# Decoder block on one core: attention output copied earlier, third products moved behind the transposes, query loads ahead of stores, DMA accumulations one per unit, Wo parts spread over the output steps

## The diff under test

Six edits. ScalarE copies the output of unit u-1 right after the normalisation of unit u, ahead of the high parts of the later narrow jobs, the first steps and the copy of P1. TensorE waits for that copy only before the third chunk of the transposes. The third job of a unit runs after the transposes, and VectorE then reads the second job at the end of the same unit. SyncE issues the query load of unit u+2 ahead of the stores of a turned head, except where the stores are those that the load reads. GpSimd issues the three accumulations of a group in three successive units, those of the last group partly within the dense steps. Of the 32 pieces of Wo, 20 in place of 16 go early, and the other 12 go one to a dense step from step 2 to 13, in place of two to a step from 2 to 9, in the order w00, w10, w01, w11.

```diff
@@ -88,7 +88,8 @@
 PAIRS = 8
 FIRST_STEPS = 2 * PAIRS
 STEP_AT = {(u, p): 2 * n + p for n, u in enumerate(range(UNITS + 1 - PAIRS, UNITS + 1)) for p in (0, 1)}
-EARLY = 2 * PAIRS
+EARLY = 2 * PAIRS + PAIRS // 2
+WO_PIECES = [(n, q) for n in (0, 1, 3, 2) for q in range(PAIRS)]
 O_STORES = {(0, 0): ("A00", "S2", "S3", "S4"), (1, 0): ("S1",), (0, 1): ("A01",), (1, 1): ("N11",)}
 
 
@@ -384,6 +385,10 @@
     def panel_of(kind, head):
         return NARROW_HEADS.index((kind, head - head % 2))
 
+
+    def turning_job(u):
+        return 7 * panel_of("q", 4 * (u // 8) + u % 4) + 5 + batch_of(u) if u >= 8 else None
+
     def steps_of(u):
         return [STEP_AT[u, p] for p in (0, 1) if (u, p) in STEP_AT]
 
@@ -520,8 +525,8 @@
                          .rearrange("(k p) c -> p k c", p=P)).then_inc(arrived[q // 4], 16)
 
         def load_wo_early(n):
-            which, q = n // PAIRS, n % PAIRS
-            if n % PAIRS == 0:
+            which, q = WO_PIECES[n]
+            if q == 0:
                 sp.wait_ge(job_done, JOBS - (4, 1, 3, 0)[which])
             if which == 0:
                 load_wo(w00, 0, 0, w00_in, q)
@@ -552,7 +557,9 @@
                 sp.wait_ge(oa_lo, s - 1)
             name = {"P2": "A01", "P3": "S4", "P6": "S2", "P7": "S3", "P5": "S1", "P4": "N11"}[OUT[m]]
             if q == 0 and name[0] == "S":
-                sp.wait_ge(s_added[name], 16 * {"S1": 4, "S2": 8, "S3": 4, "S4": 12}[name])
+                sp.wait_ge(s_added[name], 16 * {"S1": 3, "S2": 7, "S3": 4, "S4": 10}[name])
+            elif q == PAIRS - 2 and name in ("S1", "S2", "S4"):
+                sp.wait_ge(s_added[name], 16 * {"S1": 4, "S2": 8, "S4": 12}[name])
             elif q == 0:
                 for n in ((58, 59) if name == "A01" else (62, 63)):
                     sp.wait_ge(o_kept[n % 2], o_count(n))
@@ -603,9 +610,12 @@
 
         early = 0
         for u in range(1, UNITS):
+            tight = u + 2 < UNITS and (u - 1, 0) in JOB_AT and JOB_AT[u - 1, 0] == turning_job(u + 2)
+            if u + 2 < UNITS and not tight:
+                load_q(u + 2)
             if (u - 1, 0) in JOB_AT:
                 keep_turned(JOB_AT[u - 1, 0])
-            if u + 2 < UNITS:
+            if tight:
                 load_q(u + 2)
             if u % 4 == 1 and half_of(u) + 1 < HALVES:
                 load_kv(half_of(u) + 1)
@@ -632,9 +642,8 @@
             load_wo_early(n)
         for s in range(2, STEPS):
             load_step(s)
-            if s < 2 + PAIRS:
-                load_wo_early(2 * PAIRS + s - 2)
-                load_wo_early(3 * PAIRS + s - 2)
+            if EARLY + s - 2 < len(WO_PIECES):
+                load_wo_early(EARLY + s - 2)
             for t in {10: (0, 1), 11: (2, 3), 14: (4,), 16: (5,), 18: (6,), 20: (7,)}.get(s, ()):
                 sp.dma_start(resid[:, t, :], x_t[t]).then_inc(x_in[t], 16)
             if s == 4 * PAIRS - 4:
@@ -766,17 +775,14 @@
                                 in_=o_dram[source][k:k + 4].rearrange("k p c -> (k p) c"),
                                 accum_op=ALU.add, max_dma_last_dim=8192).then_inc(s_added[name], 16)
 
-        def accumulate_negated(g):
-            for n in (8 * g + 6, 8 * g + 7):
-                pool.wait_ge(o_kept[n % 2], o_count(n))
+        def accumulate_negated(g, n):
+            if n == 0:
+                for v in (8 * g + 6, 8 * g + 7):
+                    pool.wait_ge(o_kept[v % 2], o_count(v))
             if g < 4:
-                accumulate("S2", "S1", g, g)
-                accumulate("S3", "S1", g, g)
-                accumulate("S4", "S1", g, g)
+                accumulate(("S2", "S3", "S4")[n], "S1", g, g)
             else:
-                accumulate("S4", "N11", g, 4 + 2 * (g - 4) + 1)
-                accumulate("S2", "N11", g, g)
-                accumulate("S1", "N11", g, g - 4)
+                accumulate(("S4", "S2", "S1")[n], "N11", g, (4 + 2 * (g - 4) + 1, g, g - 4)[n])
 
         def accumulate_plain(g):
             for n in (8 * g + 2, 8 * g + 3):
@@ -838,11 +844,15 @@
                 narrow_sums(j)
             for f in steps_of(u + 1):
                 first_low(f)
-            if u % 8 == 2 and u >= 8:
-                accumulate_negated(u // 8 - 1)
+            if 2 <= u % 8 <= 4 and u >= 8:
+                accumulate_negated(u // 8 - 1, u % 8 - 2)
             if u % 8 == 6 and u >= 32:
                 accumulate_plain(u // 8)
-        accumulate_negated(GROUPS - 1)
+        accumulate_negated(GROUPS - 1, 0)
+        pool.wait_ge(step_done, 4)
+        accumulate_negated(GROUPS - 1, 1)
+        pool.wait_ge(step_done, 2 * PAIRS)
+        accumulate_negated(GROUPS - 1, 2)
 
     @block.scalar
     def _(act):
@@ -1032,6 +1042,8 @@
                 narrow_high(j)
             exps(u)
             normalise_wide(u)
+            if u > 0:
+                keep_out(u - 1)
             for j in jobs_of(u + 1)[1:]:
                 narrow_high(j)
             if (u + 1, 0) in STEP_AT:
@@ -1040,8 +1052,6 @@
                 keep_job(JOB_AT[u, 0])
             if (u, 0) in STEP_AT:
                 keep_first(STEP_AT[u, 0])
-            if u > 0:
-                keep_out(u - 1)
             if u % 4 == 2 and half_of(u) + 1 < HALVES:
                 k_high(half_of(u) + 1)
                 v_high(half_of(u) + 1)
@@ -1388,9 +1398,10 @@
                 c11(LASTP, 1)
             if u == 1:
                 c01(LASTP, 1)
-            for p in (1, 2):
-                if (u - 1, p) in JOB_AT:
-                    read_job(JOB_AT[u - 1, p])
+            if (u - 1, 2) in JOB_AT:
+                read_job(JOB_AT[u - 1, 2])
+            elif (u - 1, 1) in JOB_AT:
+                read_job(JOB_AT[u - 1, 1])
             if (u, 1) in STEP_AT:
                 first_weight_low(STEP_AT[u, 1])
             normalise(u)
@@ -1398,6 +1409,8 @@
                 c01(LASTP, 0)
             if (u, 0) in JOB_AT:
                 read_job(JOB_AT[u, 0])
+            if (u, 2) in JOB_AT:
+                read_job(JOB_AT[u, 1])
             if (u + 1, 0) in STEP_AT:
                 first_weight_low(STEP_AT[u + 1, 0])
         probs_low(UNITS - 1)
@@ -1514,8 +1527,9 @@
             pe.wait_ge(wide_done, u + 1)
             if u > 0:
                 pe.wait_ge(pT_lo, 3 * u)
-                pe.wait_ge(o_copied, u)
             for c in range(3):
+                if c == 2 and u > 0:
+                    pe.wait_ge(o_copied, u)
                 dst = turned_chunk(turned, mixed, c)
                 for j in CHUNKS[c][1]:
                     for i in range(j, TPB):
@@ -1625,8 +1639,8 @@
             if u > 0:
                 mix(u - 1)
             place(u, 1)
+            turn_probs(u)
             place(u, 2)
-            turn_probs(u)
         place(UNITS, 0)
         place(UNITS, 1)
         mix(UNITS - 1)
```

## What the kernel has to compute

```python
def _L0_attn_ref(hidden_states, Wq, Wk, Wv, Wo):      # 32 heads of 128, 8 key/value heads, S = 512, H = 1024
    q = (hidden_states @ Wq).reshape(B, S, nh, hd).transpose(0, 2, 1, 3)
    k = (hidden_states @ Wk).reshape(B, S, nkv, hd).transpose(0, 2, 1, 3)
    v = (hidden_states @ Wv).reshape(B, S, nkv, hd).transpose(0, 2, 1, 3)
    q = _apply_rope(q, cos, sin); k = _apply_rope(k, cos, sin)
    k = jnp.repeat(k, groups, axis=1); v = jnp.repeat(v, groups, axis=1)
    logits = jnp.einsum('bhqd,bhkd->bhqk', q, k) * scale
    logits = jnp.where(causal[None, None], logits, neg)
    attn = jax.nn.softmax(logits, axis=-1)
    out = jnp.einsum('bhqk,bhkd->bhqd', attn, v)
    return out.transpose(0, 2, 1, 3).reshape(B, S, nh * hd) @ Wo

x = x + _L0_attn_ref(_layernorm(x), Wq, Wk, Wv, Wo)                  # x: (2, 512, 1024) f32
x = x + _L0_xattn_ref(_layernorm(x), ctx, ...)      # both factors fake-quantised, then one product
x = x + _L0_ffn_ref(_layernorm(x), A_w, B_w, Wq_w, keys)  # 64 experts of rank 8, top 16
```

## Where the time went without the edit

| what | value |
|---|---|
| median of 3 runs | 1416.99 us |
| profiled execution | 1417.59 us, span 1415.8 us |
| TensorE busy | 1297.9 us (92%) |
| VectorE, ScalarE, GpSimd busy | 830.5, 771.2, 611.3 us |
| mean granted TensorE clock | 0.966 |
| TensorE busy, 205 to 1000 us | 728.2 of 795 us |
| ScalarE waiting for `oraw` loads, 195 to 1000 us | 36.5 us (22.1 in dense steps, 14.4 in first steps) |
| accumulating DMAs, from issue to landing | 12.6 and 13.8 us median, 1 MB each |

### One profiled run, no edit

The page is one execution under the profiler, slowest core; times in us unless marked ns, Lnnn a source line. Parts: engine busy times, 40 slices in busy tenths (PEclk is TensorE's granted clock), DMA queues, the critical chain, the costliest instruction groups (busy, mean ns, idle before and its releaser), DMA issues. The chain is left out here.

```text
span 1415.8 us, 19913 instructions
## 1 busy us (share of the span) xinstructions
PE 1297.9 (92%) x7025; PEld 1111.4 (78%) x7025; DVE 830.5 (59%) x1805; ACT 771.2 (54%) x1587; POOL 611.3 (43%) x454
## 2 busy tenths in 40 slices
PE   4999998999799998999999978797999998987998
PEld 4879997778678887888888867685888887766777
DVE  7687134354455554555656555353786778787863
ACT  4412246565566775777777767672333355465440
POOL 5676656566477665777776644220000000021000
PEclk9899999999899999999999998898999999999999
DMA  7033144437638548467385756849643385200001
GB/s 252 8 127 120 62 146 159 122 102 181 205 97 206 196 141 254 142 152 196 104 223 146 185 159 214 241 132 290 250 137 117 123 270 188 91 1 16 31 30 45
DMA packets 117122, 207.42 MB, mean 147 GB/s; under 512 B 10128, under 2 KB 51088, under 8 KB 113440
## 3 DMA queue, kind: packets, MB, share of 16 engines
q1 hardware_dynamic: 112992, 176.79, 38.3%
q0 software_dynamic: 4032, 29.36, 10.5%
HBM read 147.40 MB, written 88.08 MB: 166 GB/s over the span
## 5 line engine op out<-in xcount | busy, mean ns | idle before, releaser
L1215 DVE TENSOR_TENSOR pT_lo<-banks,pT_hi 128x512 fp32r<-128x512 f32 (+1 forms) x192 | 104.0, 596 | 234.2 <-ACT pT_hi L953 234.0
L1790 POOL TENSOR_TENSOR resid<-resid,colterm 128x1024 f32<-128x1024 f32 x8 | 19.9, 2493 | 370.8 <-ACT colterm L1847 281.2
L1553 PE MATMUL banks<-xc,nring_hi_b 128*128 128x512 f32 x448 | 148.1, 413 | 20.0 <-DVE n_u L1165 8.0
L1595 PE MATMUL banks<-ob_hi,oa_hi 128*128 128x512 f32 x384 | 152.1, 396 | 12.7 <-DVE ob_lo L1247 12.7
L1595 PE MATMUL banks<-ob_lo,oa_hi 128*128 128x512 f32 x384 | 151.5, 394 | 0.0
L1595 PE MATMUL banks<-ob_hi,oa_lo 128*128 128x512 f32 x384 | 151.1, 393 | 0.0
L1553 PE MATMUL banks<-xc,nring_hi_a 128*128 128x512 f32 x448 | 140.9, 396 | 5.9 <-DVE q_made L1165 5.9
L953 ACT CAST pT_hi<-banks 128x512 fp32r<-128x512 f32 (+1 forms) x192 | 86.8, 523 | 107.3 <-PE banks L1523 107.1
L937 ACT CAST oa_hi<-oraw 128x1024 fp32r<-128x1024 f32 x48 | 50.4, 1049 | 159.6 <-PE banks L1595 136.5
L719 POOL TENSOR_TENSOR q_lo<-q_raw,q_hi 128x512 fp32r<-128x512 f32 x64 | 89.8, 1405 | 107.0 <-ACT q_hi L891 107.0
L1523 PE MATMUL banks<-ident,prob 128*128 128x128 f32 x640 | 85.5, 283 | 30.8 <-ACT o_st L979 29.7
(11 more groups left out here) (245 smaller groups left out, 3480.0 us busy)
## 6 DMA issues: line engine op xcount, KB each, us to landing
q_raw<-qk_dram SPq DMA_DIRECT2D x64, 256.0 KB, 3.5
o_S<-o_st SPq DMA_DIRECT2D x64, 256.0 KB, 3.8
w<-in_L_attn_Wo SPq DMA_DIRECT2D x32, 512.0 KB, 6.4
oraw<-o_S SPq DMA_DIRECT2D x32, 512.0 KB, 3.6
nraw<-in_L_attn_Wq SPq DMA_DIRECT2D x28, 512.0 KB, 5.0
o_S<-o_S POOLq DMA_DIRECT2D x12, 1024.0 KB, 12.6
o_S<-o_N POOLq DMA_DIRECT2D x12, 1024.0 KB, 13.8
resid<-in_x SPq DMA_DIRECT2D x16, 512.0 KB, 5.2
```

The source lines that it names most:

```text
L1215: nc.vector.tensor_tensor(pT[1][:, sl], turned_chunk(turned, mixed, c), as32(pT[0][:, sl]), ALU.subtract).then_inc(pT_lo, 1)
L1553: ins = nc.tensor.matmul(job_bank(j), n_ring(a, j)[:, k * P:(k + 1) * P], xc[:, XI[p], c, k, :], start=(opens and k == 0 and n == 0), stop ...
L1595: ins = nc.tensor.matmul(step_bank(m, t), oa[a][:, s % 2, k, t * P:(t + 1) * P], ob[c][:, s % 2, k, :], start=(q == 0 and k == 0 and i == ...
```

## Timing with the edit

New time over old: 0.9507, so faster.

The changed kernel takes 1346.05 us, the median of 4 runs (1345.15 to 1348.54), against 1416.24 us of the kernel before in the same comparison: ratio 0.9507, 95% interval 0.9485 to 0.953.

A forecast was written before the change was run, and what follows sets the result against it. TensorE was taken as the bound, busy 728 of 795 us between 205 and 1000 us. Terms 20 + 20 + 5 - 6 + 5 = 44 us, discounted to 39, gave 1378 us, range 1360 to 1398.

The forecast's parts named there:

- 20 us for the third jobs: Five units with three jobs: of 25.8 us of narrow jobs held by VectorE, plus transposes between, 20 us should go.
- 20 us for the waits on the output copy: Transposes in the units: about 20 of 29.7 us waiting for ScalarE's output copy should go.
- the clock, taken as 5 us: Matmuls around the gaps: with some ten gaps fewer, a higher granted clock should save another 5 us.
- the granted clock of 0.74: Stretch of the transposes' longest copy wait, 11.4 us: TensorE busy 8.57 of 20 us at clock 0.74.
- the dense steps, taken as a loss of 1 us: Dense steps: 5 us back from fewer Wo pieces per step, against 6 us of new waits.
- 6 us for new waits: Dense steps: last Wo part just ahead of steps 8 and 12, last accumulations overlapping the steps; 6 us lost.
- late query loads: Units: ScalarE waited 22.1 us in four times for query loads before the output copy the transposes needed.
- The discount of 5 us: Whole sum: lowered from 44 to 39 us for stalls that only move to another wait.
- Its case for no gain: Late Wo pieces in steps 8 to 15 and queries colliding with accumulations: 45 us of new waits, time 1425 us.

## Afterwards

### Why the prediction was right in direction and too small

**The main cause.** Two parts of the change carry most of the 70 us. The first is the order of the third jobs. In the five units with three jobs, the third product writes the bank of the first, which VectorE reads late in the unit; with these products put back ahead of the transposes TensorE stood for 16.9 us more in five gaps, and the kernel took 1372.16 us in place of 1346.05. The second is the spacing of the accumulations. With the three 1 MB accumulations of a group started at once again, loads and stores that an engine needed landed late, and the kernel took 1372.95 us. The spreading of the accumulations alone, put into the kernel before, brought it from 1415.75 to 1383.56 us. Taken against the kernel before that ran beside each, the third jobs are worth 28 us, the accumulations 30, the earlier copy with its later wait 8, the Wo loads 7 (each give or take 5 us), and the query load nothing that can be measured; the parts sum to 73 us, about the whole.

**The idle time of the units: the sum was near, its parts were not.** The prediction took 20 us for the third jobs and 20 us for the waits on the output copy, 40 in all; TensorE's idle time in the units fell by 41.1 us, from 59.0 to 17.8. But by the names of the waits 24.5 us went at the narrow jobs (25.8 to 1.3) and all 29.7 us at the copy, and some 13 us came back at the transposes and the first output steps. Two errors nearly cancelled. The mechanism of the third jobs was the stated one: their gaps came to 16.9 us when the order was put back, and much of the rest came with the bursts, as the spreading of the accumulations alone cut the waits at the narrow jobs from 25.8 to 17.7 us.

**The step that failed: the clock, taken as 5 us.** It measured about 20 us. TensorE's busy time fell by 14.5 us in the units and 5.5 us in the dense steps with the same matmuls; 2.9 us more went in the projections ahead of the change and are not counted. The granted clock of the units rose from 0.96 to 0.99, of the steps from 0.98 to 1.00. What one gap costs is seen in the kernel before, in windows of 5 us around its longest wait:

```profile
840.00:845.00 5.00, 1.37 (x10) 1.19 (x8) 2.80 (x11) 3.86 (x12) 2.36 (x3) 1.00 0.57 156
845.00:850.00 5.00, 0.00 (x0) 0.00 (x0) 0.00 (x0) 0.00 (x0) 0.25 (x1) 0.65 0.64 159
850.00:855.00 5.00, 2.20 (x11) 2.23 (x12) 1.81 (x2) 4.23 (x7) 2.80 (x2) 0.50 0.97 262
855.00:860.00 5.00, 5.00 (x24) 4.30 (x24) 4.47 (x14) 3.69 (x12) 1.28 (x1) 0.83 1.04 367
```

The clock falls while TensorE stands, to 0.50, which is 1.2 of 2.4 GHz, and is back only some time after it works again. The ten transposes of the unit, on the timeline of the same kernel, first behind no gap and then behind this one:

```profile
762.90 1.25 PE L1523 MATMUL banks<-ident,prob 128*128 128x128 f32 x10
...
852.80 2.37 PE L1523 MATMUL banks<-ident,prob 128*128 128x128 f32 x10 [11.43 <-ACT o_st L979]
```

The Trainium skill, in "TensorE: Matmul & The Clock Gate", Part 1 on the clock gate, says that an idle TensorE falls to 1.2 GHz and has to be busy again for a while before it gets 2.4 GHz. By that rule the trace agrees: 0.65 and 0.50 in the windows above, and 2.37 us for transposes that else take 1.25.

A gap can thus cost its own length and then the slow work behind it, but the second part is no fixed rate. Over the whole change 50 us of idle time left the two stages and 20 us of busy time went with it, 0.4 us for each. Putting the third jobs back added 17.1 us idle and 7.2 us busy in the units, also 0.4; the accumulations at once 12.0 and 3.8 us there (0.3); the spreading alone took away 18.9 and 4.9 us (0.3); and putting the copy back added 6.8 us idle and no busy time. Gaps of equal length differ too: with the third jobs put back, the pair of matmuls behind one gap of 2.69 us took 0.70 us and the pair behind another 1.19 us. The prediction had the granted clock of 0.74 around the longest gap before it and did not turn it into time: the stages' busy time at a clock of 1.00 could have been read off the stretches without gaps.

**The second step that failed: the dense steps, taken as a loss of 1 us.** They became 14.4 us shorter, 8.9 us idle and 5.5 us busy. The prediction gave them 5 us back and charged 6 us for new waits, of the Wo pieces ahead of steps 8 and 12 and of accumulations among the steps. It had read TensorE's waits only up to 1000 us, 8.9 us; the steps had 12.7 us in all. The new waits hardly came: after the change ScalarE waited 1.8 us for Wo in two times, and TensorE stood idle for 3.9 us of the steps. What was missed is that the bursts of the last group were the larger cost there. With the accumulations at once again the steps took 276.0 us in place of 265.8, since one step load came 12.3 us late for ScalarE; with Wo loaded as before they took 270.7 us, of which 2.9 us are idle time. The prediction had charged the accumulations' move into the steps as a cost, and it was a gain.

**The waits for the copy had mostly another cause.** The prediction held late query loads responsible. The timelines of TensorE and ScalarE in the kernel before show what ScalarE waited for ahead of the three longest of these waits:

```profile
547.36 0.62 ACT L891 CAST q_hi<-q_raw 128x512 fp32r<-128x512 f32 x1 [6.57 <-DMA q_raw<-qk_dram]
553.52 2.37 PE L1523 MATMUL banks<-ident,prob 128*128 128x128 f32 x10 [4.17 <-ACT o_st L979]
...
850.60 0.62 ACT L920 CAST oa_hi<-oraw 128x512 fp32r<-128x512 f32 x1 [5.99 <-DMA oraw<-o_A]
...
904.66 0.62 ACT L920 CAST oa_hi<-oraw 128x512 fp32r<-128x512 f32 x1 [8.38 <-DMA oraw<-o_A]
906.87 2.37 PE L1523 MATMUL banks<-ident,prob 128*128 128x128 f32 x10 [8.36 <-ACT o_st L979]
```

Only the 4.2 us stand behind a query; the 11.4 and 8.4 us, two thirds of the 29.7, stand behind loads of first output steps. The 8.4 us went with the spreading of the accumulations alone. The 11.4 us did not: they stayed at 11.5 us there and came back at 11.4 us in the changed kernel with the copy put back. In the kernel before, SyncE issued that load at 847.76, right after four stores of a turned head for which it had waited 2.2 us on GpSimd, and it could be used 2.8 us later; it was issued late and was not slow. The edit of the copy order takes the copy out from behind it, and the time falls by 8 us only, as other gaps of the same stretch remain. The earlier query load was no part of the cure: without it the kernel took 1346.8 us.

**The discount of 5 us** for stalls that only move to another wait named a real effect and was too small for it: some 13 us moved in the units. It did not help, since what went there had been taken too small as well. Put together, 41 us idle in the units, 9 us idle in the steps and 20 us of clock are the 70 us, against 40 less 5, -1 and 5. So of the 31 us that the prediction of 39 us lacked, 15 are the clock, 10 the idle time of the steps and 6 the units. Its case for no gain, 45 us of new waits, ends by its own sum at 1423 and not 1425 us; nothing of that size was seen.

### What to carry to other kernels

When TensorE has many short gaps, price each at its length and the slow work behind it, and take the second from the trace: compare the same group of matmuls behind a gap and far from one, at several gaps, as they differ. Large transfers that nobody waits for are worth starting one at a time: here three at once delayed a query, an output store or a step load, depending on the order of the rest, and 30 us were won by spacing alone. Summing a change from single waits shows which are cured, but a wait counts only with the idle time of its whole stretch; and what ended a wait has to be followed one engine further, to what that engine had itself waited for.

### What the hardware showed that was not expected

The same bytes cost less when spaced. An accumulation of 1 MB took a median of 12.6 or 13.8 us from issue to landing when three were started together, and 10.3 or 9.9 us when one was started per unit; the longest landing of a query load fell from 18.1 to 12.9 us, while its median stayed near 3.5 us (3.5 and 3.8).

It was not the load on the DMA engines that told the stretches with gaps from those without. Windows of the kernel with the bursts put back, and of the changed kernel, at about the same place:

```profile
320.00:350.00 30.00, 24.89 (x128) 21.30 (x127) 13.46 (x36) 15.14 (x38) 18.00 (x15) 0.94 0.97 281
```

```profile
320.00:350.00 30.00, 30.00 (x167) 26.22 (x167) 17.67 (x45) 20.00 (x48) 23.62 (x21) 1.00 1.03 290
```

Both move 281 to 290 GB/s with the engines full, and only the first has TensorE idle, for 5.1 us. The share of busy DMA engines thus did not tell whether a needed transfer would be late. The Trainium skill, "DMA: Bandwidth & Descriptors", section "Queues, rings and completion order", says that each DMA engine takes turns between the queues that have work, a packet at a time; no run here shows those turns, so how a burst of three delays a store more than a single one does stays open.
